# A recurrent cell and feed-forward block on 8 cores: bfloat16 W_hh for steps 3 to 9, its bound and float16 parts in later steps, three x products together, small loads first

## What was changed

1. Steps 3 to 9 multiply by `whh_rough`, a bfloat16 copy of W_hh without a scale, made by POOL (two blocks) and DVE (the rest) as the blocks land; the state goes to bfloat16 as well, and the sums of x and bias come in through bfloat16 copies (`rough_gates`) that POOL makes for each step.
2. The bound of W_hh is taken in step 3 (was step 2), `whh_hi` is made in steps 4 and 5 by ACT and DVE (was between steps 2 and 3), and `whh_lo` in steps 5 to 10 (was 3 to 10). The x part of the candidate is scaled in ten single operations on POOL, one in each of the steps 6 to 15 (was one of 1,024 columns ahead of step 3 and two single ones).
3. The products of x with W_ih are made for three steps together (was five); those of 3, 4 and 5 follow ahead of step 3, those of 6 to 9 lie in steps 3 to 7.
4. The small loads are issued by SyncE ahead of x (was by ACT, beside it), and `carry` behind W_hh.
5. The first block of W_hh is summed by DVE in step 0 (was ACT), and ACT sums w1 in steps 6 to 11, three pieces a step (was 4 to 11, two a step).

```diff
@@ -105,8 +105,9 @@
     LOADS = 4
     SPLITS = 3 * KC
     RING = 3
-    AHEAD = 8
-    TOGETHER = 5
+    AHEAD = 6
+    TOGETHER = 3
+    ROUGH = 6
     G3 = 3 * P
 
     ctx = ExitStack()
...
@@ -182,6 +184,9 @@
         xT = stage[:, 2 * W:2 * W + KC * T].rearrange("p (k n) -> p k n", k=KC)
         wih_again = raw[:, 2 * P:2 * P + W].rearrange("p (k j n) -> p k j n", k=KC, j=KC)
         x_again = late[:, 0:KC * T].rearrange("p (k n) -> p k n", k=KC)
+        whh_rough = late[:, :].bitcast(BF16).rearrange("p (k j n) -> p k j n", k=KC, j=KC)
+        rough_gates = base[:, :, :].rearrange("p i n -> p (i n)")[:, 0:ROUGH * G3 // 2].bitcast(BF16)\
+            .rearrange("p (i n) -> p i n", i=ROUGH)
         w12t = stage[:, 0:KC * H].bitcast(BF16).rearrange("p (j k n) -> p j k n", j=2, k=KC)
         w3t = stage[:, KC * H:KC * H + HC * D // 2].bitcast(BF16).rearrange("p (k n) -> p k n", k=HC)
         weight_flat = [w12t[:, 0, :, :].rearrange("p k n -> p (k n)"), w12t[:, 1, :, :].rearrange("p k n -> p (k n)"),
...
@@ -296,33 +307,27 @@
             return slice(j * CHUNKS, (j + 1) * CHUNKS)
 
 
-        X_JOBS = [(BLIND + i, 1) for i in range(2 * (STEPS - AHEAD))]
         X_MATMULS = KC * KC
+        X_JOBS = {BLIND: [(6, 0), (6, 1)], BLIND + 1: [(7, 0)], BLIND + 2: [(7, 1), (8, 0)],
+                  BLIND + 3: [(8, 1), (9, 0)], BLIND + 4: [(9, 1)]}
...
-        READY = (4, 20, 34)
+            return {7: 6, 8: 7, 9: 8}.get(i, 0)
+
+        def to_take(t):
+
+
+            return [t + 1] if TOGETHER + 2 <= t + 1 < STEPS and t > BLIND else []
+
+        READY = (6, 20, 34)
         MEAN = (12, 26, 40)
         AT_ONCE = 2
-        SPLIT_AT = (3, 3, 4, 4, 5, 5, 6, 6, 7, 8, 9, 10)
+        SPLIT_AT = (5, 6, 6, 7, 7, 8, 8, 9, 9, 10, 10, 10)
         LOG = MEAN[-1] + 1
         NEWTON = 3
 
@@ -333,7 +338,7 @@
 
         def act_abs(i, since):
             if i == 0:
-                return [m for m in (2 * since, 2 * since + 1) if 0 <= since < PIECES // 2]
+                return [m for m in range(3 * since, 3 * since + 3) if 0 <= m < PIECES]
             return [m for m in (3 * since, 3 * since + 1) if m < PIECES]
...
@@ -368,6 +373,10 @@
 
         @block.sync
         def _(sp):
+            sp.dma_start(identf[:, :], ident).then_inc(small_in, 16)
+            sp.dma_start(b_in, b_rows).then_inc(small_in, 16)
+            sp.dma_start(b_to_in, b_to).then_inc(small_in, 16)
+            sp.dma_start(h_given[:, :, :], h0_t).then_inc(small_in, 16)
             sp.dma_start(xT[:, :, :], x_t.rearrange("(k p) n -> p k n", p=P)).then_inc(x_in, 16)
             for k in range(KC):
                 sp.dma_start(wih[:, k, :, :], w_ih[k * P:(k + 1) * P, :].rearrange("p (j n) -> p j n", j=KC))\
...
                 sp.dma_start(whh_raw[:, k, j, :], rows[k, :, j, :]).then_inc(whh_in[n], 16)
+            sp.dma_start(carry_h[:, :], carry).then_inc(carry_in, 16)
             for i, w in enumerate((w1, w2, w3)):
...
-            def scale_x(first, places):
-
-                pool.wait_ge(x_sb, first + len(places))
-                pool.tensor_scalar(gates[:, places[0]:places[-1] + 1, quarter(XN)],
-                                   gates[:, places[0]:places[-1] + 1, quarter(XN)], C, None, ALU.mult)\
+            def round_roughly(k):
+
+                pool.wait_ge(whh_in[k], 16)
+                pool.tensor_copy(whh_rough[:, k, :, :], whh_raw[:, k, :, :]).then_inc(rough_by_pool, 1)
+
+            def round_gates(t):
+
+                pool.wait_ge(x_sb, t + 1)
+                pool.wait_ge(hn_sb, 1)
+                at_least(pool, first_ps, main_count.inputs(t) - ROUGH)
+                pool.tensor_copy(rough_gates[:, (t - BLIND) % ROUGH, :], gates[:, place(t), 0:G3])\
+                    .then_inc(rough_gates_done, 1)
+
+            def scale_x(s):
+
+                pool.wait_ge(inner_done, s + 1)
+                pool.wait_ge(scales_done, 1)
+                pool.tensor_scalar(gates[:, s, quarter(XN)], gates[:, s, quarter(XN)], C, None, ALU.mult)\
                     .then_inc(xn_scaled, 1)
...
@@ -529,6 +552,10 @@
 
             for t in range(MAIN):
                 s = place(t)
+                if t < 2:
+                    round_roughly(t)
+                if BLIND < t + 1 < BASE:
...
@@ -539,12 +566,11 @@
                     share_of_old(t, starts[:, (t + SKIPPED) // STEPS % 2, :] if s == 0 else states[:, s - 1, :])
                 if t + 1 < MAIN and differs(kind(t + 1)):
                     less_base(t, place(t + 1) == 0, place(t + 1), main_count.stored(t + 1 - STEPS))
+                if t + 1 == BLIND:
+                    round_gates(BLIND)
                 whole_state(t, BLIND <= t + 1 < LAST)
-                if t == BLIND - 1:
-                    pool.wait_ge(scales_done, 3)
-                    scale_x(0, [place(i) for i in range(AHEAD)])
-                for i in x_ready(t):
-                    scale_x(i, [place(i)])
+                if BASE - 4 <= t < BASE - 4 + STEPS:
+                    scale_x(t - BASE + 4)
                 if BASE <= t + 1 < LAST:
                     keep_base(t + 1)
...
@@ -616,10 +642,14 @@
 
             def put_gates(t, c):
 
+                if c is main_count and t < BASE:
+                    pe.wait_ge(rough_gates_done, main_count.inputs(t))
+                    pe.matmul(all_sums(t)[:, HN:UPDATE, :], by_h[:, :], rough_gates[:, (t - BLIND) % ROUGH, 0:2 * P],
+                              start=True, stop=False, skip_group_check=True)
+                    pe.matmul(sums(t, UPDATE), by_h[:, :], rough_gates[:, (t - BLIND) % ROUGH, 2 * P:],
+                              start=True, stop=False, skip_group_check=True)
+                    return
                 if c is main_count:
-                    if t < STEPS:
-
-                        pe.wait_ge(x_sb, t + 1)
                     at_least(pe, gates_kept, c.stored(min(t - 4, LAST - 1)))
                 else:
...
@@ -728,29 +763,31 @@
                     if k == 1 and i == 1:
                         pe.wait_ge(bias_sb, 1)
                         to_row(rowm[:, KC + 1:KC + 2], max_done, 1)
-                    if k == 1 and i == TOGETHER - 1:
-                        everywhere(P, 1)
                 if k == 0:
-                    pe.wait_ge(small_in, 80)
+                    pe.wait_ge(small_in, 64)
                     pe.matmul(shift_bank[:, :], b_to_in, b_in, start=True, stop=True, skip_group_check=True)\
                         .then_inc(bias_ps, 1)
+                if k == 1:
+                    everywhere(P, 1)
             x_matmuls(TOGETHER, None)
-            x_matmuls(TOGETHER + 1, 0)
-            to_row(rowm[:, KC:KC + 1], max_done, 2)
-            x_matmuls(TOGETHER + 1, 1)
-            everywhere(P + 1, 2)
-            for i in range(TOGETHER + 2, AHEAD):
-                x_matmuls(i, None)
-            pe.wait_ge(scales_done, 3)
-            pe.wait_ge(hn_sb, 1)
-            for t in range(BLIND - 1, MAIN):
+            x_matmuls(TOGETHER + 1, None)
+            pe.wait_ge(by_h_done, 1)
+            put_gates(BLIND, main_count)
+            x_matmuls(TOGETHER + 2, None)
+            for t in range(BLIND, MAIN):
                 s, mode = place(t), kind(t)
                 if t == BLIND:
-                    pe.wait_ge(whh_hi_done, KC + 1)
-                if mode != "blind":
-                    pe.wait_ge(change_done, main_count.inputs(t))
-                    first_products(t, change_hi[:, t % RING, :], whh_hi).then_inc(first_ps, 1)
-                    update_products(t, change_hi[:, t % RING, :], whh_hi).then_inc(update_ps, 1)
+                    pe.wait_ge(rough_by_pool, 2)
+                    pe.wait_ge(rough_by_dve, 3)
+                if t == BASE:
+                    pe.wait_ge(hi_by_act, 2)
+                    pe.wait_ge(hi_by_dve, 2)
+                pe.wait_ge(change_done, main_count.inputs(t))
+                state, w = (rough_change(t), whh_rough) if mode == "coarse" else (change_hi[:, t % RING, :], whh_hi)
+                first_products(t, state, w).then_inc(first_ps, 1)
+                update_products(t, state, w).then_inc(update_ps, 1)
+                if t == BLIND:
+                    to_row(rowm[:, KC:KC + 1], max_done, 2)
                 if t in MEAN:
                     i = MEAN.index(t)
                     pe.wait_ge(abs_done, i + 1)
@@ -761,14 +798,16 @@
                     at_least(pe, gates_kept, main_count.stored(t - 3))
                     first_products(t - 1, change_hi[:, (t - 1) % RING, :], whh_lo)
                     update_products(t - 1, change_hi[:, (t - 1) % RING, :], whh_lo).then_inc(rest_ps, 1)
-                if (job := x_part(t, 0)) is not None:
+                for n, job in enumerate(X_JOBS.get(t, [])):
                     x_matmuls(*job)
+                    if t == BLIND and n == 0:
+                        everywhere(P + 1, 2)
+                if t + 1 == BASE:
+                    pe.wait_ge(scales_done, 3)
                 if t + 1 < MAIN:
```

(132 more changed lines are left out.)

31 lines of the change are left out of this document (16 added, 15 removed).

## What the kernel has to compute

```python
def cell(h, x):                      # x: 4 x 512 tokens of 512, scanned over the tokens
    gi = x @ W_ih + b_ih
    gh = h @ W_hh + b_hh             # W_ih, W_hh: 512 x 1536
    i_r, i_z, i_n = split(gi, 3); h_r, h_z, h_n = split(gh, 3)
    r, z = sigmoid(i_r + h_r), sigmoid(i_z + h_z)
    n = tanh(i_n + r * h_n)
    return (1 - z) * n + z * h
h = scan(cell, cond_2048, x)
a = silu(bit_linear(h, w1, g1)) * bit_linear(h, w2, g2)     # 512 -> 2048
out = x + bit_linear(a, w3, g3)                             # 2048 -> 512
# bit_linear(x, w, g): 8-bit rounding of g * rmsnorm(x), times w rounded to three values
```

## The kernel as it stood

| | |
|---|---|
| median of 3 executions | 249.7 us (249.46 to 250.16) |
| the profiled execution's own time | 250.36 us |
| its span, core 0, the slowest | 248.6 us |
| the spans of the eight cores | 242.7 to 248.6 us |
| granted TensorE clock, mean of core 0 | 0.933 |
| busy share of the span: PE, DVE, ACT, POOL | 69%, 67%, 58%, 42% |

### Its profile

How to read it: one execution, slowest core, us unless ns; L and a number is a source line. 1 busy time by engine, 2 the same in 40 slices (tenths; PEclk the granted TensorE clock), 3 DMA queues, 4 the chain that set the end, 5 groups by cost and what they waited for, 6 DMA issues and landing times.

```text
span 248.6 us, 7964 instructions; the slowest of 8 cores (242.7 to 248.6 us)
## 1 busy us (share of the span) xinstructions
PE 170.7 (69%) x3211; PEld 114.3 (46%) x3214; DVE 166.7 (67%) x476; ACT 145.2 (58%) x384; POOL 104.2 (42%) x224
## 2 busy tenths in 40 slices
PE   0099987696578887677877777775446515986790
PEld 0034334353357666566766656664335413342350
DVE  0004377688777888887788888567656765789931
ACT  2004555356775887976577787447575734668710
POOL 0002123433453334555555555346883812575200
PEclk9999999889999999999999999799985875999797
DMA  5999999100000055340004558000000000000011
GB/s 121 304 332 344 337 330 280 63 1 3 3 1 3 5 189 177 150 173 3 3 16 161 171 171 245 15 3 16 16 15 13 17 8 11 0 0 3 3 42 51
DMA packets 8007, 23.59 MB, mean 95 GB/s; under 512 B 908, under 2 KB 2836, under 8 KB 6812
## 3 DMA queue, kind: packets, MB, share of 16 engines
q1 hardware_dynamic: 7500, 22.68, 28.4%
q10 hardware_dynamic: 464, 0.35, 0.7%
HBM read 21.98 MB, written 0.52 MB: 91 GB/s over the span
## 4 chain that ended last, share of the span: by engine, by line
DVE 23%; POOL 22%; PE 21%; issue 15%; ACT 9%; DMA 5%; SPq 1%; POOLq 1%; DVEq 0%; ACTq 0%
PE banks L603 7%; PE banks L645 6%; POOL room_a L436 5%; POOL share_old L426 5%; DVE change_flat L1054 5%; DMA stage<-w_ih 4%; POOL states L446 4%; PE banks L698 4%; DVE change_hi L1058 3%; DVE share_new L1039 2%; ACT reset L840 2%; DVE inner L1031 2%; DVE late L1179 1%; PE banks L628 1%; POOL at L482 1%
## 5 line engine op out<-in xcount | busy, mean ns | idle before, releaser
L645 PE MATMUL banks<-whh_hi,change_hi 128*32 128x256 f16 x752 | 30.6, 283 | 44.0 <-DVE change_hi L1058 42.6
L645 PEld LDWEIGHTS banks<-whh_hi,change_hi 128*32 128x32 f16 x752 | 16.4, 98 | 56.4 <-DVE change_hi L1058 53.7
L603 PE MATMUL banks<-stage 128*32 128x384 f32 x320 | 32.2, 544 | 11.9 <-DMA stage<-w_ih 11.8
L426 POOL TENSOR_TENSOR share_old<-update,states 128x128 f32<-128x128 f32 x45 | 21.0, 466 | 40.9 <-ACT update L842 38.5
L446 POOL TENSOR_TENSOR states<-share_new,share_old 128x128 f32<-128x128 f32 x50 | 22.7, 455 | 35.9 <-DVE change_flat L1054 33.1
L840 ACT ACTIVATE reset<-banks 128x128 f32<-128x128 f32 x47 | 13.0, 276 | 41.4 <-PE banks L645 41.4
L957 ACT ACTIVATE raw<-raw,at 128x512 f32<-128x512 f32 x48 | 31.7, 710 | 0.0
L603 PEld LDWEIGHTS banks<-stage 128*32 128x32 f32 x320 | 11.3, 119 | 26.5 <-issue 25.5
L950 ACT ACTIVATE scr<-raw 128x512 f32<-128x512 f32 x38 | 23.3, 617 | 0.0
L1114 DVE TENSOR_SCALAR stage<-raw 128x512 bf16<-128x512 f32 x48 | 22.8, 475 | 0.0
L628 PE MATMUL banks<-gates,identf 128*128 128x256 f32 x60 | 22.7, 462 | 0.0
(11 more groups left out here) (158 smaller groups left out, 360.8 us busy)
## 6 DMA issues: line engine op xcount, KB each, us to landing
raw<-w SPq DMA_DIRECT2D x12, 1024.0 KB, 6.4
stage<-w_ih SPq DMA_DIRECT2D x4, 768.0 KB, 13.3
stage<-w_hh SPq DMA_DIRECT2D x3, 768.0 KB, 18.6
gains<-g SPq DMA_DIRECT2D x1, 1024.0 KB, 26.5
stage<-w_hh SPq DMA_DIRECT2D x2, 384.0 KB, 20.7
stage<-x_t SPq DMA_DIRECT2D x1, 640.0 KB, 7.7
gains<-g SPq DMA_DIRECT2D x2, 256.0 KB, 25.4
stage<-x_res SPq DMA_DIRECT2D x1, 512.0 KB, 8.5
```

Source lines behind the costliest of these rows:

```text
L426: pool.tensor_tensor(share_old[:, :], update, before, ALU.mult).then_inc(old_done, 1)
L603: return pe.matmul(x_home(i)[tile(j), P:], xT[:, k, tile(place(i))], wih[:, k, j, :], start=(k == 0), stop=(k == KC - 1), skip_group_check ...
L645: last = pe.matmul(all_sums(t)[tile(j), HN:UPDATE, :], state[:, tile(k)], w[:, k, j, 0:2 * P], start=False, stop=False, skip_group_check=True)
```

## On the chip

The edit cost 1.6% of the run time.

The changed kernel took 253.81 us (median of 4, 252.82 to 254.84) against 249.7 us: ratio 1.0163, 95% interval 1.012 to 1.0206, so 4.1 us slower. Medians here are of all executions of a kernel, ratios and their intervals of those alone in which neither half of the chip ran slower than the other. The profiled execution took 252.82 us, with spans of 245.7 to 250.8 us; core 6 is the slowest. The mean of the eight spans went from 245.6 to 248.2 us.

What follows compares the result with a forecast made beforehand. The stretch to step 12 was taken as bound by a chain of x products, blind steps, W_hh's scale and float16 copy, then coarse steps. Net 2.8 - 2.2 - 0.4 = 0.2 us gain: 249.5 us, range 246.8 to 252.3.

Steps and rivals of the forecast that it cites:

- a gain of 2.8 us ahead of step 3: Stretch up to step 3: step 0 begins near 24.3 us, 3 us earlier; step 3's products at 38.7, gaining 2.8 us.
- 34.8 us for the nine steps from step 3's products to step 12's, against 32.6: Steps 3 to 12: whh_hi, eleven splits and two-half x products between steps make 34.8 us against 32.6, 2.2 lost.
- the half clock of step 4 is in the 32.6 already: Steps 3 to 12: the 32.6 us measured before already contains step 4's half clock and step 3's scale wait.
- ScalarE's third piece and POOL's scaling add up to 0.4: Between step 3 and 12: ACT's third piece of w1 and POOL's scaling together lose up to 0.4 us.
- what is won or lost by step 12 is kept to the end: After step 12: the net 0.2 us gain stays to the end, since all later work hangs on the chain.
- The way to slower that was named: Steps 3 and 4: PE stays at half clock, their x halves cost 1.2 us more each, time 252.5; slower chance 0.38.

## Afterwards

### Why the prediction was wrong

The forecast was 249.5 us, hardly any change, within 246.8 to 252.3; measured were 253.8 us, 4.1 us slower.

**The main cause.** The work on W_hh that the change defers does not vanish: it lands on VectorE in steps 5 to 11 (each counted from the transpose of its input to the next), whose chain also needs VectorE. Most of it are the twelve splits, the operations of 0.8 us that make `whh_lo`. After the transpose that ends the making of a step's input, VectorE has about 1.1 us until the sigmoid is back; in step 7 two splits and the taking of an x product (its sum with the bias, moved to the state buffer) took 2.2 us (1.68 + 0.54), and the step lasted 3.96 us, where steps 7 and 8 without the splits took 3.4 and 3.0. With the twelve splits left out the changed kernel took 249.25 us, 4.9 us less than with them (ratio to the kernel before 0.9968 instead of 1.0163). Left out of the kernel before, the same splits gave a ratio of 0.999 (0.9962 to 1.0019), so they cost it at most 1 us. The work is the same in both. What differs is what stands together in one gap: before, no step held more than two splits, one of the four steps with two held an x product too, and from step 8 on there was one a step; after, two stood in each of steps 7 to 10, twice with an x product, and three in step 11, the last of which TensorE then waited for.

**Step "a gain of 2.8 us ahead of step 3": mis-sized.** Step 3's products came 1.2 us earlier in the mean of the cores (40.3 to 39.1). I had x products for three steps instead of five save about 5 us up to step 0, W_ih land 1.4 us later, and step 0 begin 3 us earlier. From the first x product to step 0 the change saved 3.0 us (14.9 to 11.9), W_ih came 1.0 us later, and step 0 began 2.0 us earlier. Then the x product of step 5, set ahead of step 3 behind an idle stretch of 4.04 us of TensorE, took 4.48 us, partly at half clock (1.2 of 2.4 GHz); at full clock its two halves take 2.9. That TensorE would idle there and lose clock was in the forecast; its size was not all in it. With the x products of steps 5 to 9 cut to a quarter, step 3's products came 3.0 us earlier, and the kernel took 3.1 us less. In the code the x product of step 5 waits for nothing of its own: it stands behind the sums of step 3, for which TensorE idles. To put it ahead of them was not tried.

**Step "34.8 us for the nine steps from step 3's products to step 12's, against 32.6": mis-sized as well.** The mechanism was right, VectorE's work and two halves of x between the steps, and so were most terms: on the profiled core the products of steps 3 to 12 started 4.27, 3.14, 3.63, 3.95, 3.96, 3.96, 4.92, 3.35 and 5.01 us apart, 36.2 us in all, where I had 4.3, 3.2, 4.1, 4.1, 3.75, 3.75, 4.1, 3.5 and 4.0. Two terms carry the miss. From step 11 to 12 (5.01 for 4.0) I had counted the three splits on VectorE but not who waits for the last of them: TensorE, which idled 1.45 us and then had the products with the low part and the next sums at half clock ahead of step 12. From step 9 to 10 (4.92 for 4.1) TensorE ran at half clock. In the mean of the cores the same stretch lost 4.0 us against the kernel before (32.1 to 36.0), where I had 2.6 with the extra 0.4 for ScalarE and GpSimd. So at step 12 the two steps together were 1.6 and 1.4 us too hopeful: a lead of 0.2 us was a lag of 2.8.

**Step "the half clock of step 4 is in the 32.6 already"**, so that the nine steps of the changed kernel were added up without half clock. It left step 4, but not the kernel. By the clock's records a core spent, in the mean, 12.4 us of its first 100 at 1.2 GHz, against 1.7 before: ahead of step 3, near step 9, and, on six of the eight cores, after step 11. Each time TensorE had stood idle or lightly loaded: in the 6.4 us up to the last of these falls it was busy 2.64. Without the splits, with shorter steps, it was 7.3 us: the fall after step 11 was gone on all cores, that near step 9 on four, and that ahead of step 3 on none. The Trainium skill, in "TensorE: Matmul & The Clock Gate", Part 1, says that the clock's level follows how busy the engine has been, and the trace agrees in kind. So a step that gets longer can cost twice: the same 16 products took 0.62 us at 2.4 GHz and 1.04 at 1.2.

**Step "ScalarE's third piece and POOL's scaling add up to 0.4".** With the splits away steps 10 and 11 took 3.17 and 3.14 us instead of 2.96, which is 0.4 us, at the full load of ScalarE (10.3 of 12 us). In the changed kernel VectorE's longer steps hid it. GpSimd's share in it was not separated.

**Step "what is won or lost by step 12 is kept to the end".** In the traces, nearly: from 2.9 us at step 13 the distance went to 3.8 at step 20, and 2.4 at step 49. The 0.9 us of steps 18 to 20 did not go with the splits (0.7 without them); the last section shows what they go with. Why the distance shrinks after step 20 is open. The median is 4.1 us higher, for two reasons: the profiled execution of the kernel before was one of its longer ones, and over all executions the mean of the eight spans differs by 3.3 us (244.7 to 248.0); and the slowest core counts, whose span went from 248.2 to 251.8 us.

**The way to slower that was named** gave 252.5 us, by half clock in steps 3 and 4. Half clock came ahead of step 3 and near steps 9 and 11 instead, and the larger part of the loss was VectorE's; that its number lies near the measured one is luck.

**What the parts were worth.** Three x products together, alone in the kernel before, took 248.15 us against 249.19 (ratio 0.9955, 0.992 to 0.9991), the one gain clear of the noise. The small loads ahead of x cost about 1 us by the traces and the ratios: issued by ScalarE again, the changed kernel took 252.53 us, though the intervals overlap. The change as a whole put the input of step 4 3.2 us ahead, of which three x products together alone give 0.9; the bfloat16 copy was not run alone. The deferred splits and the waits behind them took that and more. Even without any splits the changed kernel is not clearly faster than the kernel before (249.25 us against 250.01, and 249.6 for the kernel before without splits).

### What to carry to other kernels

Work that leaves the start of a chain and goes between its steps is free only up to each step's own gap: count the gap of the engine that gets it (here 1.1 us a step), add all that already stands there, and spread it; the same twelve operations cost at most 1 us spread and 4.9 us crowded. For deferred work look up who waits for the last piece, and whether that moment moved. And when a step gets longer, ask what the idle time does to TensorE's clock.

### What the runs showed of the hardware

In the kernel before, an addition on VectorE with both inputs in the state buffer took 0.55 us where GpSimd had begun a multiplication just ahead of it, and 0.29 us where that multiplication was in its last 0.1 us. The Trainium skill, in "SBUF — State Buffer", "Who interferes with whom", says that a VectorE instruction with two inputs in the state buffer contends with a GpSimd instruction that reads it, over a pair of ports that the two engines share and that one holds alone; the trace agrees in kind. So taking work off VectorE can move an operation into such a meeting: without splits the coarse steps 6 to 8 of the kernel before all took 3.25 us, where one with a single split had taken 2.99.

In step 19 of the changed kernel TensorE stopped between two like instructions, waiting for nothing that the profile shows. The timeline of core 5:

```profile
97.32 0.41 PE L685 MATMUL banks<-share_old,carry_h 128*32 128x128 f32 x3
98.80 0.31 PE L685 MATMUL banks<-share_old,carry_h 128*32 128x128 f32 x3 [1.08 <-issue]
```

The interval from step 19 to 20 was 4.44 us in the mean, and 4.30 without the splits, against 3.69 before. It goes with the packets of the DMA queue that the profile marks "q8 instruction". I take them for the loading of TensorE's code, as one comes for each 250 of its instructions in the mean. On core 5 one ran from 96.46 to 97.37 us, and TensorE went on 1.4 us after its end. The seven traces have 52 such stops of TensorE longer than 0.45 us between 20 and 230 us, and 51 of them end 1.2 to 1.6 us after the end of a packet of this queue. In the changed kernel, with the splits and without, the packet began 0.52 to 1.78 us after step 19's transpose, and the interval to step 20 grew with it from 3.75 to 5.14 us. This is read from the records; no run moved the code or the packet.
